# Deformable convolution: other column tiles for sampling and tap sum, with one source and with two

**Profiler page.** One profiled execution on the slowest core, in us unless ns is written; L12 is line 12 of the kernel. 1 busy time (PEld: TensorE's weight loads), 2 busy tenths in 40 slices (PEclk: granted clock), 3 DMA queues, 4 the chain that ended last, 5 costly groups with the idle time before them and its releaser, 6 DMA issues.

```text
span 4834.3 us, 204328 instructions
## 1 busy us (share of the span) xinstructions
PE 4162.3 (86%) x73184; PEld 3178.2 (66%) x73184; DVE 2924.5 (60%) x5838; ACT 2780.4 (58%) x6651; POOL 1143.2 (24%) x655
## 2 busy tenths in 40 slices
PE   4997997898898799798799699688888887888887
PEld 3775675676576576476577477476666765677776
DVE  4784784785685686586487488354444435455554
ACT  2893884785686596487498388243333333344443
POOL 0440341341342242243143144011111101111110
PEclk8998998899899899799799799888888898889899
DMA  3442442442442442443344344644444436444443
GB/s 123 119 125 75 121 126 73 120 125 70 124 125 76 116 125 77 109 125 97 97 125 112 85 125 121 172 114 102 109 97 111 102 86 164 109 112 114 114 114 77
DMA packets 253669, 533.42 MB, mean 110 GB/s; under 512 B 61488, under 2 KB 161328, under 8 KB 235824
## 3 DMA queue, kind: packets, MB, share of 16 engines
q1 hardware_dynamic: 253072, 524.86, 42.1%
HBM read 468.16 MB, written 56.45 MB: 109 GB/s over the span
## 4 chain that ended last, share of the span: by engine, by line
PE 74%; issue 9%; SPq 8%; DMA 3%; ACT 2%; DVE 2%; POOL 1%; POOLq 1%; ACTq 0%; DVEq 0%
PE P L534 26%; PE PS L548 25%; PE PS L560 16%; PE P L505 6%; SPq L386 4%; SPq L378 3%; DMA HB<-off_store 1%; ACT H L805 1%; DMA off_store<-FOFF 1%; PE PS L505 1%; DVE FOFF L989 1%; ACT YC L742 1%; DVE ST L993 0%; DVE ST L992 0%; DMA VT<-ht_store 0%
## 5 line engine op out<-in xcount | busy, mean ns | idle before, releaser
L872 DVE TENSOR_TENSOR A<-P,YC 121x384 f32<-121x384 f32 (+1 forms) x4608 | 2313.0, 550 | 1311.8 <-ACT YC L742 932.5
L534 PE MATMUL P<-HL,SEL 32*121 32x384 f16 (+1 forms) x21504 | 1618.6, 313 | 366.9 <-issue 266.6
L742 ACT ACTIVATE YC<-P 121x384 f32<-121x384 f32 (+1 forms) x4608 | 1727.1, 439 | 115.4 <-PE P L534 103.5
L534 PEld LDWEIGHTS P<-HL,SEL 32*121 32x121 f16 (+1 forms) x21504 | 1061.6, 119 | 775.9 <-issue 454.2
L548 PE MATMUL PS<-A,VT 121*32 121x144 f32 (+1 forms) x32768 | 1353.6, 305 | 114.8 <-issue 82.8
L548 PEld LDWEIGHTS PS<-A,VT 121*32 121x32 f32 (+1 forms) x32768 | 971.5, 115 | 451.6 <-issue 207.1
L1053 POOL CAST HL<-DIST 128x1152 f16<-128x1152 f32 x320 | 365.7, 1143 | 3430.1 <-DVE DIST L877 3365.3
L719 ACT ACTIVATE SMP<-PS 128x432 f32<-128x432 f32 (+1 forms) x1152 | 567.0, 492 | 717.9 <-PE PS L548 716.7
L560 PE MATMUL PS<-SMP,CW 128*128 128x128 f32 x6912 | 862.0, 281 | 5.2 <-ACT SMP L719 5.2
L560 PEld LDWEIGHTS PS<-SMP,CW 128*128 128x128 f32 x6912 | 800.9, 193 | 88.4 <-issue 77.5
L1055 POOL TENSOR_TENSOR HL<-DIST,HL 128x1152 f16<-128x1152 f32 x320 | 769.1, 2403 | 133.8 <-issue 74.5
(11 more groups left out here) (56 smaller groups left out, 580.8 us busy)
## 6 DMA issues: line engine op xcount, KB each, us to landing
HB<-off_store SPq DMA_DIRECT2D x2560, 72.0 KB, 2.5
VT<-ht_store SPq DMA_DIRECT2D x256, 512.0 KB
VT<-ht_store SPq DMA_DIRECT2D x768, 132.0 KB
VT<-ht_store SPq DMA_DIRECT2D x256, 88.0 KB
ht_store<-A SPq DMA_DIRECT2D x80, 256.0 KB, 3.5
off_store<-FOFF SPq DMA_DIRECT2D x160, 128.0 KB, 2.5
A<-x_dram SPq DMA_DIRECT2D x2, 2048.0 KB, 10.1
H<-x_dram SPq DMA_DIRECT2D x2, 2048.0 KB, 15.5
```

Of the source, the lines that this page charges most:

```text
L534: mm = nc.tensor.matmul(dst, SEL[q, table, 0:sh.npos], hats, start=part == 0, stop=part == 1)
L742: nc.scalar.activation(YC[0:sh.npos, g % X_SLOTS, 0:sh.size], P[0:sh.npos, g % Y_SLOTS, 0:sh.size], ACT.Copy).then_inc(y_ready, 1)
L872: return nc.vector.tensor_tensor(dst, x, y, ALU.mult)
```

**Timings so far.**

- time, median of 3: 4814.95 us (4804.08 to 4822.14)
- profiled execution: 4836.05 us, span 4834.3 us
- TensorE busy: 4162.3 us (86%), 73184 matmul and as many weight-load instructions
- VectorE busy: 2924.5 us (60%)
- ScalarE busy: 2780.4 us (58%)
- GpSimd busy: 1143.2 us (24%)
- `spread` L534, matmul: 21504 instructions, 1618.6 us busy
- `sample` L548, matmul: 32768 instructions, 1353.6 us busy
- `deform` L560, matmul: 6912 instructions, 862.0 us busy
- `PS` to `SMP` L719: 1152 instructions, 567.0 us busy
- instruction fetch (queue q8): 448 packets, 7.34 MB

**Reference program.**

```python
def _deform_conv2d(x, offset, w, b):
    off = offset.reshape(Bn, K * K, 2, Hh, Ww)
    py = base_y + off[:, :, 0]
    px = base_x + off[:, :, 1]
    sampled = jax.vmap(_bilinear_sample)(x, py, px)      # 9 taps, bilinear
    return jnp.einsum('bckhw,ock->bohw', sampled, wk) + b[None, :, None, None]

def _block(x, dc_w, dc_b, of_w, of_b, dw, db):
    h = relu(_deconv2d(x, dc_w, dc_b))
    offset = _conv2d(h, of_w, of_b, PAD)
    return relu(_deform_conv2d(h, offset, dw, db))

x = _block(x, *layer0); in_prev = zeros_like(x)
for i in range(1, 4):
    in_cur = x + in_prev
    x = _block(in_cur, *layer_i)
    in_prev = in_cur
x_cat = concatenate((x, in_module), axis=1)              # two sources, 64 channels
offset = _conv2d(x_cat, fin_off_w, fin_off_b, PAD)
result = input + _deform_conv2d(x_cat, offset, fin_dcn_w, fin_dcn_b)
```

**Patch.** With two sources, each sampling matmul now takes both sources of one image as 64 columns of weights, so two column tiles instead of four work side by side; `VT` and `ht_store` hold the sources of an image next to each other. `SMP` then has (image of a pair, source, channel) on partitions and the pairs side by side. The tap sum contracts both sources at once, with 64 columns of weights and one column tile for each pair of images: 9 taps x 2 pairs in place of 18 products of 128 columns.

With one source, the four column tiles of 32 take two images and two halves of the taps: taps 0 to 4 and taps 4 to 8, five each (tap 4 is sampled twice, and its second copy has zero weight). A unit has 80 columns in place of 144, and there are 16 units in place of 8. The tap sum is 5 steps x 2 pairs in place of 9 products. The parts of a chunk stay three in either case. The store of the transposed pixels of the last layer now comes after the transposes of its second source.

```diff
+        self.halves = 3 - sources
+        self.taps = TAPS if sources == 2 else 5
+        self.unit = self.taps * BPX
+        units = [(w, pair) for w in range(self.blocks) for pair in range(2)]
+        count = {4: 2, 8: 3, 16: 6}[self.blocks * sources]
+        step = 2 // sources
+        edges = [(len(units) // step * n + count - 1) // count * step for n in range(count + 1)]
...
-        CW = sb("CW", [128, 2, TAPS * 128])
+        CW = sb("CW", [128, TAPS * 64])
...
-                for unit in range(UNITS):
-                    for n in range(BANKFULS):
-                        if final:
-                            store_ht(sources, unit, 0, n)
-                        else:
-                            store_ht(sources, 0, unit, n)
-                    if final:
+                    for half in range(UNITS) if final and unit == 1 else [] if final else [unit]:
                         for n in range(BANKFULS):
-                            store_ht(sources, unit, 1, n)
+                            store_ht(sources, half, n)
...
             def sample(sh, a_buf, vt_buf, first, units, same_window=False):
-                for v, (w, source) in enumerate(units):
+                for v, (w, pair) in enumerate(units):
                     for n in range(sh.tiles):
...
-                        for img in range(IMG):
-                            q = slice(CH * img, CH * (img + 1))
+                        vt = vt_tile(sh, vt_buf, n, 0 if same_window else first + w)
+                        for i, h in itertools.product(range(2), range(sh.halves)):
+                            img = 2 * pair + i
+                            wide = CH * sh.sources
+                            q = 64 * i + wide * h
+                            tap = TAPS * img + 4 * h
                             mm = nc.tensor.matmul(
-                                PS[q, 144 * v:144 * v + 144].rearrange("p (k y x) -> p k y x", k=TAPS, y=BLK),
-                                vt_tile(sh, vt_buf, n, 0 if same_window else first + w, source)[:, q],
-                                a[:, TAPS * img:TAPS * (img + 1), :, at:at + BLK],
+                                PS[q:q + wide, sh.unit * v:sh.unit * (v + 1)].rearrange("p (k y x) -> p k y x", k=sh.taps, y=BLK),
+                                vt[:, img, :],
+                                a[:, tap:tap + sh.taps, :, at:at + BLK],
                                 start=n == 0, stop=n == sh.tiles - 1)
...
             def deform(sh, smp):
-                products = [(s, k) for s in range(sh.sources) for k in range(TAPS)]
-                for n, (s, k) in enumerate(products):
-                    rhs = SMP[:, smp, 0:sh.smp_size].rearrange("p (w s k a) -> p w s k a", s=sh.sources, k=TAPS,
-                                                               a=BPX)[:, :, s, k, :]
-                    mm = nc.tensor.matmul(PS[:, 0:CPX], CW[:, s, 128 * k:128 * (k + 1)], rhs,
-                                          start=n == 0, stop=n == len(products) - 1)
+                for k in range(sh.taps):
+                    for pair in range(2):
+                        rhs = SMP[:, smp, 0:sh.smp_size].rearrange("p (w s k a) -> p w s k a", s=2, k=sh.taps,
+                                                                   a=BPX)[:, :, pair, k, :]
+                        mm = nc.tensor.matmul(PS[64 * pair:64 * (pair + 1), 0:CPX], CW[:, 64 * k:64 * (k + 1)], rhs,
+                                              start=k == 0, stop=k == sh.taps - 1)
...
-    def diagonal(w):
+    def half_taps(w):
+        full = np.zeros((2, 2, CH, 5, 2, CH), w.dtype)
+        for i in range(2):
+            full[i, 0, :, :, i] = w[:, 0:5]
+            full[i, 1, :, 1:5, i] = w[:, 5:9]
+        return full.reshape(128, 5 * 64)
```

More of the change, by code:

```diff
@@ L1 @@
+import itertools
 import concourse.bass as bass
@@ L81, in __init__ @@
         self.size = 3 * self.px
-        units = [(w, s) for w in range(self.blocks) for s in range(sources)]
-        count = {4: 2, 8: 3, 16: 6}[len(units)]
-        edges = [(len(units) * n + count - 1) // count for n in range(count + 1)]
+        self.halves = 3 - sources
[5 more added lines that the diff above has]
+        edges = [(len(units) // step * n + count - 1) // count * step for n in range(count + 1)]
         self.parts = [units[a:b] for a, b in zip(edges, edges[1:])]
@@ L96, in __init__ @@
         self.ps_uses = self.batches * count + 1
-        self.smp_size = BLOCKS * sources * TAPS * BPX
+        self.smp_size = BLOCKS * 2 * self.unit
 def build(nc, t):
@@ L201, in h_view, with staged @@
             return H[:, bass.ds(start, rows * HP)].rearrange("p (r c) -> p r c", c=HP)[:, :, 0:cols]
-        def staged(source):
-            return (A if source == 0 else VT)[:, :, :].rearrange("p a b -> p (a b)")
+        def staged(sources, unit, n, count):
+            width = 512 * sources
+            return (A if unit == 0 else VT)[:, :, :].rearrange("p a b -> p (a b)")[0:count, width * n:width * (n + 1)]
         def sheet(unit, n):
-            return SHEETS * unit + 128 * n, min(128, SHEETS - 128 * n), 512 * (BANKFULS * unit + n)
+            return SHEETS * unit + 128 * n, min(128, SHEETS - 128 * n)
         def out_view(group, row, col, cols):
@@ L219, in stripe_place, with vt_tile @@
             return UNIT_ROWS * unit + STRIPE_ROWS * (j // 2), COLS * (j % 2)
-        def vt_tile(sh, buf, tile, w, source):
-            n = (tile * BLOCKS + w) * sh.sources + source
-            return VT[0:sh.npos, buf, 128 * n:128 * (n + 1)]
+        def vt_tile(sh, buf, tile, w):
+            width = sh.sources * 128
+            at = (tile * BLOCKS + w) * width
+            return VT[0:sh.npos, buf, at:at + width].rearrange("p (i c) -> p i c", i=IMG)
         def smp_px(buf, sh, w, s, count):
-            at = TAPS * BPX * (w * sh.sources + s)
-            return SMP[:, buf, at:at + TAPS * BPX * count]
+            at = sh.unit * (w * 2 + s)
+            return SMP[:, buf, at:at + sh.unit * count]
         def norm(group, n):
@@ L300, in turns @@
                 n += 3
-            for k in range(BLOCKS // 2 * sh.sources):
+            for k in range(BLOCKS):
                 T["sample", k], T["read", k] = n, n + 1
@@ L347, in layer_start, with store_ht @@
                     load_normal(0)
-                    for s in range(2):
-                        sp.dma_start(CW[:, s, :], t["fin_dcn_w"][s]).then_inc(sum_loaded, 16)
-                else:
[L351 to L360, removed]
+                    sp.dma_start(CW[:, :], t["fin_dcn_w"]).then_inc(sum_loaded, 16)
+                else:
+                    sp.dma_start(CW[:, 0:5 * 64], t["dcn_w"][bass.ds(layer, 1)].rearrange("a p c -> (a p) c")).then_inc(sum_loaded, 16)
+            def store_ht(sources, unit, n):
+                sp.wait_ge(ht_copied, (UNITS * (sources - 1) + unit) * BANKFULS + n + 1)
+                first, count = sheet(unit, n)
+                width = sources * 128
+                dst = bass.AP(ht_store[sources - 1].ap().tensor, (MARGIN * LANE_COLS + first) * width,
+                              [[width, count], [LANE * width, LANES], [1, width]])
+                sp.dma_start(dst, staged(sources, unit, n, count).rearrange("p (t c) -> p t c", c=width)).then_inc(ht_stored, 16)
             def store_offsets(n):
@@ L475, in step @@
                     sp.wait_ge(off_stored[slot], 32 * ITEMS // OFF_SLOTS)
-                wait_alone(sp, ht_stored, 16 * BANKFULS * UNITS * sources)
+                wait_alone(sp, ht_stored, 16 * BANKFULS * UNITS)
                 if final and group < GROUPS - 1:
@@ L515, in transposes @@
                         pe.wait_ge(ht_copied, use - 3)
-                    first, count, _ = sheet(unit, n)
+                    first, count = sheet(unit, n)
                     at = HP + LANES * first
@@ L643, in fallback @@
                             spread(sh, g, 0, 0, 3, 2).then_inc(turn, 1)
-                        for k in range(BLOCKS // 2 * sh.sources):
+                        for k in range(BLOCKS):
                             pe.wait_ge(turn, base + T["sample", k])
-                            units = [divmod(n, sh.sources) for n in (2 * k, 2 * k + 1)]
+                            units = [(k, 0), (k, 1)]
                             sample(sh, 0, 0, 0, units, same_window=True).then_inc(turn, 1)
@@ L687, in step @@
                     mm.then_inc(off_full, 1)
-                wait_alone(pe, sum_loaded, 16 * (LAYERS + 2) if final else 16 * (layer + 1))
+                wait_alone(pe, sum_loaded, 16 * (layer + 1))
                 sampling(pe, bar_count, final, body_of, fallback)
@@ L718, in read_part @@
                     act.wait_ge(ps_full, c * sh.ps_uses + use + 3)
-                    nc.scalar.activation(smp_px(0, sh, b * sh.blocks + w, s, count), PS[:, 0:TAPS * BPX * count],
+                    nc.scalar.activation(smp_px(0, sh, b * sh.blocks + w, s, count), PS[:, 0:sh.unit * count],
```

(28 more changed lines are left out.)

**Effect.** Change in run time: -6.5%.

| | before | after |
|---|---|---|
| time, median | 4818.55 us (4804.08 to 4835.76, 4 runs) | 4505.7 us (4504.03 to 4512.85, 4 runs) |
| ratio | | 0.9352, 95% interval 0.9319 to 0.9385 |
| profiled span | 4834.3 us | 4502.9 us |
| first transposes of the last layer at | 3040.6 us | 3023.0 us |
| from there to the end | 1793.7 us | 1479.9 us |

The kernel is 313 us faster. By the two profiles 314 us of the difference lie in the last layer and 18 us in the first four; that is 331 us together, as the profiled execution of the kernel before was its slowest (4836 us).

The account below looks back on a forecast made before the run. The prediction took instruction supply to TensorE, about 18 per us, as the bound: +600 us in the first four layers and -290 us in the last sum to +310 us, giving 5125 us, range 4600 to 5330.

Parts of the forecast that it names:

- +600 us in the first four layers: First four layers: a chunk goes from 130 to 196 instructions, 10.9 us at 18 per us, 2.35 us more, times 256.
- -290 us in the last: Last layer: a chunk falls from 26 us to about 21.5 us, 4.5 us less, times 64 chunks.
- the tap sum at half its time: Last layer: the tap sum of 4.29 us a chunk halves.
- most of the waits for instructions gone: Last layer: waits for instructions mostly go, part of the 4.5 us less a chunk; sampling keeps its column time.
- 290 instructions a chunk: Last layer: a chunk falls from 144 + 256 + 36 = 436 to 290 instructions.
- about 18 instructions per us is all that TensorE gets: TensorE, whole kernel: instructions reach it at about 18 per us sustained, read from the convolution and the last layer's average.
- the last layer's 16.8 per us: Last layer: 5040 instructions in 300 us on average, with TensorE idle for 55 us of them, read as limited supply.
- Nothing in this trace goes faster than about 31 ns.: TensorE, whole trace: no instruction issues faster than about 31 ns; sampling instructions of 144 columns cost 30.6 ns each.
- the 17 ns: One-source sampling, first four layers: time the streams need for an instruction of 80 columns.
- TensorE sets the pace: First four layers: in 1000 to 1020 us TensorE is busy for all 20 us, ScalarE for 18.2, VectorE for 16.3.
- The other side in the forecast: Supply no limit, short matmuls at 17 to 25 ns, early layers level or gaining, near 4600 us; faster had chance 0.34.

**Why the prediction was wrong: an average with pauses in it was taken for TensorE's limit.**

The forecast was 5125 us, from +600 us in the first four layers and -290 us in the last. Measured were 4505.7 us, and by the profiles -18 and -314 us.

**Main cause of the gain.** It is the last layer, in its two-source form: with that form alone the kernel took 4519 us against 4818. Of the 314 us, about 115 are the tap sum, which does 18 instructions of 64 weight columns on each of two column tiles at once in 2.19 us instead of 36 of 128 columns in 4.29. That was shown by doing this tap sum twice, so that it costs what it did before: the kernel rose from 4506 to 4613 us only. The other 200 us or so come with shorter code, in good part because the loop body is no longer fetched again on every pass. The body of two chunks had 872 matmul instructions and now has 616. The trace has the old body fetched again and again, in 3100 to 3900 us of the last layer (packets, MB, share):

```profile
q8 instruction: 131, 2.15, 1.3%
```

and the new one hardly at all, in 3100 to 3700 us:

```profile
q8 instruction: 11, 0.18, 0.1%
```

TensorE stood idle in mid-group while that went on, as in this part of the kernel before, where a group of 48 sampling instructions breaks off:

```profile
4114.50 1.43 PE L548 MATMUL PS<-A,VT 128*32 128x144 f32 x38
4118.96 1.17 PE L548 MATMUL PS<-A,VT 128*32 128x144 f32 x10 [3.03 <-issue]
...
4125.85 2.60 PE L534 MATMUL P<-HL,SEL 32*128 32x192 f16 x30 [2.43 <-issue]
4128.38 3.11 PE L548 MATMUL PS<-A,VT 128*32 128x144 f32 x48
```

The last row shows the second half of the price: after the pause the same 48 instructions take 3.11 us instead of 1.68, at the lower clock (0.56 granted in 4125 to 4130, so mostly 1.2 GHz). Over the last layer idle time fell from 294 to 175 us and the clock rose from 0.87 to 0.91. That the length of the body matters was shown by unrolling the changed kernel's last layer to four chunks, 1232 matmul instructions for the same work: fetch rose from 3.74 to 6.31 MB, idle time to 233 us, and the time to 4578 us. That loop is passed 14 times instead of 28, at 5.1 us a pass. At that price the 28 passes of the kernel before would be 144 of the 200 us; whether the rest is a dearer pass or the 128 sampling instructions that a chunk has lost stays open.

The Trainium skill, in "Runtime: NRT & Kernel Launch", section "Instruction fetch mechanics", gives TensorE an instruction memory of 128 KiB, 2048 instructions, filled in blocks of 16 KiB. The trace agrees with the block (7.34 MB in 448 packets is 16.4 KB each). With as many weight loads as matmuls, 784 matmuls make 1568 instructions and 872 make 1744; the first was kept and the second was not. The waits and register instructions of the body come on top and were not counted, so the border may well be the page's number. The section also says that a taken branch outside a window of two blocks forces a fetch. The loops of 1744 and 2464 instructions do pause on each pass. But a body of 1568 instructions, by the page's figures about six such blocks, looped without one, so on that point the measurement decides.

**Last layer, forecast -290 us, measured -314: right in direction and near in size, in part by luck.** The forecast had the tap sum at half its time (137 us, measured 115) and most of the waits for instructions gone (about 150 us, measured 200 with what the clock gave back). It counted 290 instructions a chunk where there are 308, as it halved the tap sum's instructions, of which there are 36 before and after. And the waits went for a reason that it did not name: not fewer instructions per us, but a body that stays.

**The step that failed: "about 18 instructions per us is all that TensorE gets".** It was read from averages with something else in them. One was the convolution, with 324 matmul instructions in 10 us and then only 205. The second stretch is no slower supply: the convolution ends in it, and 16 transposes and a pause follow. These rows of the kernel before split it (window, its length, then busy us and instructions of TensorE, its weight loads, VectorE, ScalarE and GpSimd, the clock and the DMA's share and GB/s), and the queue line is that of the first 15 us:

```profile
1160.00:1175.00 15.00, 15.00 (x478) 12.34 (x474) 5.99 (x8) 5.50 (x8) 0.00 (x0) 1.00 0.01 3
1175.00:1180.00 5.00, 3.57 (x51) 2.36 (x22) 3.39 (x5) 3.42 (x5) 0.00 (x0) 1.00 0.02 3
```
```profile
q8 instruction: 3, 0.05, 1.2%
```

This is straight-line code that is fetched as it runs (3 packets, where 1000 to 1100 us have none), and 478 instructions in 15 us are 32 per us. The other average was the last layer's 16.8 per us. It holds a pause of about 6.5 us on each pass of the loop and the lower clock behind it; between pauses the rate is above 18:

```profile
4100.00:4110.00 10.00, 9.96 (x220) 8.34 (x214) 7.20 (x15) 4.17 (x14) 3.53 (x2) 1.00 0.42 114
```

So no run shows a limit of 18 per us, and the loop of the first four layers had no such pauses. After the change it runs 196 instructions in about 8.6 us, 23 per us; with the body unrolled from 392 to 784 instructions the kernel still took 4503 us. The forecast's +600 us were -18.

**"Nothing in this trace goes faster than about 31 ns."** Nearly true of the trace, and no limit: 144 columns in four tiles took that long. The 80-column instructions went at 17.5 ns, which is the 17 ns that the forecast had worked out for the columns and then set aside. One-source sampling costs 0.06 to 0.10 us more in each of three parts, the tap sum 0.96 us less (2.27 to 1.31): 0.7 us of TensorE work a chunk was saved.

**"TensorE sets the pace" in the first four layers: wrong in a way that the busy time hides.** TensorE was busy for all of 1000 to 1020 us. Yet 0.7 us x 256 chunks = 179 us of saved work gave 14 us (4519 us without the one-source form, 4506 with it). The spreading after it grew by 170 us: the group behind the tap sum took 1.58 us instead of 0.89, all of it counted as busy. ScalarE takes the distances for 1.25 us at that time, and its copies that clear the spreading's banks wait behind them; before, a tap sum of 2.27 us covered them. With ScalarE's distances cut to a ninth the group was back at 0.89 us, yet the kernel took 4492 us, as TensorE then waited 158 us for window loads. Those are issued by SyncE, whose DMA issues take 8.7 us a chunk in either kernel. Cutting the rows that each offset load writes from 16 to 2 gave 4490 us, and both cuts together 4336: two limits at nearly one height, of which either hides the other. What the one-source form would be worth with both out of the way stays open, since the kernel before was not run with both cuts.

**The other side in the forecast** was that supply is no limit, with the early layers level or a little faster and the last layer's gain kept, near 4600 us, with chance 0.34. That is what happened. Its time was 94 us too high, and not by its own terms: level early layers and -290 us from 4815 give 4525 us, within 20 us of the result; 4600 has no working behind it.

**What to carry to other kernels.**

When an engine idles on "issue", look at the instruction queue's bytes and at where the pauses lie before taking a rate from it: here straight-line code went at 32 instructions per us, and a loop too long to stay paused for 5 to 7 us on each pass. A loop body shortened from 872 to 616 matmul instructions went with more gain here (about 200 us, not all of it shown to be the fetch) than the halved tap sum in it (115 us). Before an average becomes a limit, split its window in two and see what else is in it. Before work is taken off the busiest engine, add up one period of every queue, the DMA issues too: a queue that issues for 7.8 us of an 8.7 us chunk, with hardly a gap, can be a limit, though no page of the profile calls it busy. Where one cut gives little, try it together with a second before dropping it: 14 and 16 us alone were 170 us together.

**What the runs showed of the hardware.**

- Instruction supply to TensorE: bodies of 392, 616, 688 and 784 matmul instructions (with as many weight loads) looped with next to no fetch, bodies of 872 and 1232 were fetched on each pass and cost a pause of 6.5 and 5.4 us a pass. Straight-line code that was fetched as it ran went at 32 matmul instructions per us.
- Column tiles: 80-column fp32 instructions with 32 weight columns, each with its own weight load, went at 17.5 ns in four column tiles (16 more of them took 0.28 us more); with 64 weight columns in two column tiles, 128 moving columns took 1.31 us for 20 instructions, 66 ns each.
- DMA issues on SyncE: an offset load of 16 rows takes 3.84 / 8 = 0.48 us of the queue, of 2 rows 3.21 / 8 = 0.40 us, so most of it does not go with the rows; a window load takes 3.98 / 4 = 1.0 us.
- VectorE and GpSimd: a VectorE instruction with two SBUF inputs that meets GpSimd's two-input subtraction lasts about until that ends, up to 2.54 us instead of 0.34, and the kernel in which most of them met it was 430 us slower. The Trainium skill, in "SBUF — State Buffer", section "SBUF: two separate sides", calls the port pair of the two engines an exclusive lock, held for the whole instruction; the rows agree (2.13 us on VectorE, ending 0.15 us after GpSimd's 2.41 us). An engine that is made faster can move work into such a meeting, as cutting ScalarE's distances did in the kernel before.
